# A segmented softmax scan in another form, and mean chunks brought in at another rhythm

## What was changed

In the second node pass, chunk m * 5 // 8 + 4 of the means is loaded at half m instead of m // 2 + 4 at each even half. In the last block the maximum's scan computes max(state, score) + mark, shifted by one position, so that it holds the maximum carried in from the edges before; a single-column operation sets its first column. One subtraction, score minus carried maximum, replaces two subtractions and a minimum; ScalarE splits it into its negative and its positive part and takes both exponentials, the weight into SBUF and the decay factor into a PSUM bank, from which the two sums' scans read it. The step lists of VectorE and ScalarE are put in another order.

```diff
@@ -1067,8 +1067,8 @@
                     first = DUP if m >= HALVES - 2 else 0
                     sp.dma_start(nodes(out, m, m % SLOTS, first), half(m % SLOTS, first)).then_inc(g_store[m % SLOTS], 16)
                 def load_next_means(m, k):
-                    c = m // 2 + 4
-                    if m % 2 == 0 and c < ECH:
+                    c = m * 5 // 8 + 4
+                    if c > (m - 1) * 5 // 8 + 4 - (m == 0) and c < ECH:
                         sp.wait_ge(m_scat[c % 4], 16 * TE * (c // 4))
                         load_means(sp, c)
                 pipelined(sp, HALVES, [(0, load), (2, load_next_means), (5, keep)])
@@ -1395,8 +1395,8 @@
 
 
         i_q, i_x1, i_cont, i_scat = ([sem(f"i_{n}{k}") for k in range(4)] for n in ("q", "x1", "cont", "scat"))
-        i_k, i_kq, i_s, i_mark, i_nb, i_max, i_edge, i_diff, i_cap, i_exp = (
-            sem("i_" + n) for n in ("k", "kq", "s", "mark", "nb", "max", "edge", "diff", "cap", "exp"))
+        i_k, i_kq, i_s, i_mark, i_nb, i_edge, i_max, i_gap, i_cut, i_exp, i_decay = (
+            sem("i_" + n) for n in ("k", "kq", "s", "mark", "nb", "edge", "max", "gap", "cut", "exp", "decay"))
         i_v, i_w, i_sum, i_log, i_rec, i_attn, i_o, i_out, i_first = (
             sem("i_" + n) for n in ("v", "w", "sum", "log", "rec", "attn", "o", "out", "first"))
 
@@ -1404,12 +1404,12 @@
             fin, x1 = mean_rows, [tiles(b) for b in buf[4:8]]
             qs, oo, ee = ([b[:, 0:CE] for b in q] for q in (spare[0:4], spare[4:8], spare[8:12]))
             ring = hn[0][:, :, :].rearrange("p t f -> p (t f)")
-            mx = [ring[:, k * CE:k * CE + CE + 1] for k in range(4)]
-            dd = [b[:, 0:CE] for b in spare[20:24]]
+            mx, below = ([ring[:, k * CE:k * CE + CE] for k in q] for q in ((0, 1), (2, 3)))
+            gap, above = ([b[:, 0:CE] for b in q] for q in (spare[20:22], spare[22:24]))
             kq, wv = ([b[:, 0:CE] for b in spare[q:q + 2]] for q in (12, 14))
             nb, ll, aa = ([b[:, 0:CE] for b in q] for q in (buf[8:10], buf[10:12], buf[0:4]))
             cont = [b[0:1, q:q + CE // 2].bitcast(bf16) for b, q in ((nmr, 0), (nmr, CE // 2), (rstd, 0), (rstd, CE // 2))]
-            pK, pC, pV = (bank[i] for i in (0, 3, 4))
+            pK, pC, pV, pD = (bank[i] for i in (0, 3, 4, 7))
             pS, pO = bank[1:3], bank[5:7]
 
             @block.gpsimd
@@ -1435,13 +1435,20 @@
             def _(act):
                 def starts(c, k):
                     after(act, i_mark, c)
-                    after(act, i_cap, c, 2)
+                    after(act, i_max, c, 2)
                     nc.scalar.activation(nb[c % 2], pC[:, 0:CE], ACT.Identity, scale=BIG, bias=epsc[:, 3:4]).then_inc(i_nb, 1)
 
+                def cut(c, k):
+                    after(act, i_gap, c)
+                    nc.scalar.activation(below[c % 2], gap[c % 2], ACT.Relu, scale=-1.0)
+                    nc.scalar.activation(above[c % 2], gap[c % 2], ACT.Relu).then_inc(i_cut, 1)
+
                 def exp(c, k):
-                    after(act, i_cap, c)
-                    nc.scalar.activation(ee[k], ee[k], ACT.Exp)
-                    nc.scalar.activation(dd[k], dd[k], ACT.Exp).then_inc(i_exp, 1)
+                    after(act, i_cut, c)
+                    after(act, i_sum, c, 4)
+                    nc.scalar.activation(ee[k], below[c % 2], ACT.Exp, scale=-1.0).then_inc(i_exp, 1)
+                    after(act, i_sum, c, 1)
+                    nc.scalar.activation(pD[:, 0:CE], above[c % 2], ACT.Exp, scale=-1.0).then_inc(i_decay, 1)
 
                 def inverses(c, k):
 
@@ -1455,7 +1462,7 @@
                     after(act, i_o, c)
                     wait_stored(act, i_scat[k], c, k, TE)
                     nc.scalar.copy(fin[k], pO[c % 2][0:TP, :].rearrange("p (t f) -> p t f", t=TE)).then_inc(i_out, 1)
-                pipelined(act, ECH, [(3, exp), (4, inverses), (7, put), (1, starts)])
+                pipelined(act, ECH, [(3, cut), (3, exp), (4, inverses), (1, starts), (7, put)])
 
             @block.tensor
             def _(pe):
@@ -1465,7 +1472,8 @@
 
                 def scores(c, k):
                     after(pe, i_kq, c)
-                    after(pe, i_diff, c, 2)
+                    after(pe, i_gap, c, 2)
+                    after(pe, i_edge, c, 1)
                     nc.tensor.matmul(pS[c % 2][:, 0:CE], blk[:, :], kq[c % 2], start=True, stop=True).then_inc(i_s, 1)
 
                 def marks(c, k):
@@ -1492,7 +1500,6 @@
 
             @block.vector
             def _(dve):
-                nc.vector.memset(mx[0][:, 0:1], 0.0)
                 nc.vector.memset(ll[1], 0.0)
                 nc.vector.memset(oo[3], 0.0).then_inc(i_first, 1)
                 dve.wait_ge(i_first, 1)
@@ -1505,24 +1512,28 @@
                     nc.vector.scalar_tensor_tensor(kq[c % 2], pK[:, 0:CE], cols[:, BK:BK + 1], qs[k],
                                                    ALU.add, ALU.mult).then_inc(i_kq, 1)
 
-                def maximum(c, k):
-                    after(dve, i_s, c)
+                def first(c, k):
+                    s = c % 2
                     after(dve, i_nb, c)
                     after(dve, i_max, c, 1)
-                    if k == 0 and c > 0:
-                        nc.vector.tensor_copy(mx[0][:, 0:1], mx[3][:, CE:CE + 1])
-                    nc.vector.tensor_tensor_scan(mx[k][:, 1:CE + 1], nb[c % 2], pS[c % 2][:, 0:CE],
-                                                 mx[(k - 1) % 4][:, CE:CE + 1] if c else mx[0][:, 0:1], ALU.add, ALU.max).then_inc(i_max, 1)
-
-                def differences(c, k):
+                    if c == 0:
+                        nc.vector.tensor_copy(mx[s][:, 0:1], nb[s][:, 0:1]).then_inc(i_edge, 1)
+                    else:
+                        nc.vector.scalar_tensor_tensor(mx[s][:, 0:1], pS[1 - s][:, CE - 1:CE], mx[1 - s][:, CE - 1:CE],
+                                                       nb[s][:, 0:1], ALU.max, ALU.add).then_inc(i_edge, 1)
+
+                def maximum(c, k):
+                    s = c % 2
+                    after(dve, i_s, c)
+                    after(dve, i_edge, c)
+                    nc.vector.tensor_tensor_scan(mx[s][:, 1:CE], pS[s][:, 0:CE - 1], nb[s][:, 1:CE], mx[s][:, 0:1],
+                                                 ALU.max, ALU.add).then_inc(i_max, 1)
+
+                def gaps(c, k):
+                    s = c % 2
                     after(dve, i_max, c)
-                    nc.vector.tensor_tensor(dd[k], mx[k][:, 0:CE], mx[k][:, 1:CE + 1], ALU.subtract)
-                    nc.vector.tensor_tensor(ee[k], pS[c % 2][:, 0:CE], mx[k][:, 1:CE + 1], ALU.subtract).then_inc(i_diff, 1)
-
-                def cap(c, k):
-
-                    after(dve, i_diff, c)
-                    nc.vector.tensor_tensor(dd[k], dd[k], nb[c % 2], ALU.min).then_inc(i_cap, 1)
+                    after(dve, i_cut, c, 2)
+                    nc.vector.tensor_tensor(gap[s], pS[s][:, 0:CE], mx[s], ALU.subtract).then_inc(i_gap, 1)
 
                 def weigh(c, k):
                     after(dve, i_exp, c)
@@ -1534,15 +1545,16 @@
                     s = c % 2
                     after(dve, i_sum, c, 1)
                     after(dve, i_log, c, 2)
-                    nc.vector.tensor_tensor_scan(ll[s], dd[k], ee[k], ll[1 - s][:, CE - 1:CE], ALU.mult, ALU.add)
+                    after(dve, i_decay, c)
+                    nc.vector.tensor_tensor_scan(ll[s], pD[:, 0:CE], ee[k], ll[1 - s][:, CE - 1:CE], ALU.mult, ALU.add)
                     after(dve, i_w, c)
-                    nc.vector.tensor_tensor_scan(oo[k], dd[k], wv[s], oo[(k - 1) % 4][:, CE - 1:CE],
+                    nc.vector.tensor_tensor_scan(oo[k], pD[:, 0:CE], wv[s], oo[(k - 1) % 4][:, CE - 1:CE],
                                                  ALU.mult, ALU.add).then_inc(i_sum, 1)
 
                 def attend(c, k):
                     after(dve, i_rec, c)
                     nc.vector.tensor_tensor(aa[k], oo[k], aa[k], ALU.mult).then_inc(i_attn, 1)
-                pipelined(dve, ECH, [(1, times), (2, maximum), (5, attend), (2, differences), (3, weigh), (2, cap),
+                pipelined(dve, ECH, [(2, first), (1, times), (2, maximum), (5, attend), (2, gaps), (3, weigh),
                                      (3, accumulate)])
```

## The computation

```python
h = relu(layernorm(x))
x = x + elu(batchnorm(concat(h, agg) @ W2 + b2))    # agg: mean of the edge features per target
h = relu(layernorm(x))
scores = einsum('ehd,ehd->eh', q[dst], k[src]) / 4  # q, k, v: projections of h
ex = exp(scores - segment_max(scores, dst)[dst])
alpha = ex / (segment_sum(ex, dst)[dst] + 1e-16)
x = x + segment_sum(alpha[:, :, None] * v[src], dst) @ Wo.T + bo
```

## Baseline

| what | value |
|---|---|
| median of the timed runs | 2009.91 us |
| the profiled execution's own time | 2018.34 us |
| its span in the profile | 2016.6 us |
| VectorE (DVE) busy | 1774.9 us, 88% |
| GpSimd (POOL) busy | 1336.8 us, 66% |
| ScalarE (ACT) busy | 1486.7 us, 74% |
| last block: scans on DVE, L1514, L1537, L1539 | mean 1246, 1251, 1232 ns, 50 of each |
| last block: L1519, L1520, L1525, L1544 on DVE | mean 671, 670, 667, 652 ns, 50 of each |
| last block: scatters on POOL, L1189 | 313.7 us busy, mean 1569 ns, 200 of them; 160.8 us idle before them |
| last block: L1443, L1444 on ACT | mean 619, 608 ns, 50 of each |

### Its profile

The page is one execution under the profiler, slowest core; times in us unless marked ns, Lnnn a source line. Parts: engine busy times, 40 slices in busy tenths (PEclk is TensorE's granted clock), DMA queues, the critical chain, the costliest instruction groups (busy, mean ns, idle before and its releaser), DMA issues. The chain is left out here.

```text
span 2016.6 us, 30375 instructions
## 1 busy us (share of the span) xinstructions
PE 1532.9 (76%) x7418; PEld 961.8 (48%) x7418; DVE 1774.9 (88%) x5331; ACT 1486.7 (74%) x3215; POOL 1336.8 (66%) x1010
## 2 busy tenths in 40 slices
PE   2888888832699996899999994777777677776762
PEld 1777777700465664555555552444444233333331
DVE  5999999789787873999999994999999599999990
ACT  2999999876455554999999993999999445554440
POOL 3766666468788852865555566888884048888887
PEclk9999999955799998999999997999999899999985
DMA  5999999589799974899999986788887334433421
GB/s 159 293 290 288 288 290 286 178 297 353 249 305 286 312 222 143 267 311 306 305 310 309 306 278 166 211 229 231 227 231 197 102 88 105 104 99 89 109 72 36
DMA packets 294162, 450.07 MB, mean 223 GB/s; under 512 B 83614, under 2 KB 197380, under 8 KB 287716
## 3 DMA queue, kind: packets, MB, share of 16 engines
q1 hardware_dynamic: 157490, 296.30, 48.2%
q10 hardware_dynamic: 56498, 89.70, 13.6%
q0 software_dynamic: 80000, 62.14, 12.9%
HBM read 244.71 MB, written 205.20 MB: 223 GB/s over the span
## 5 line engine op out<-in xcount | busy, mean ns | idle before, releaser
L1189 POOL DMA_INDIRECT out_rows<-gram,scai x200 | 313.7, 1569 | 160.8 <-ACT gram L1457 100.8
L434 POOL DMA_INDIRECT mean_d<-gram,scai x200 | 245.8, 1229 | 204.6 <-issue 103.2
L407 POOL DMA_INDIRECT bufs<-in_x,srci x200 | 242.2, 1211 | 138.8 <-issue 80.0
L1033 POOL DMA_INDIRECT gram<-mean_d,srci x200 | 272.6, 1363 | 75.5 <-issue 65.2
L1154 PE MATMUL bank<-bufs,w2s 128*128 128x512 f32 x392 | 216.2, 633 | 31.7 <-DVE bufs L1098 31.2
L614 PE MATMUL bank<-hn 128*128 128x129 f32 x1568 | 192.1, 281 | 55.8 <-ACT hn L579 53.1
L614 PEld LDWEIGHTS bank<-hn 128*128 128x128 f32 x1568 | 182.7, 195 | 67.2 <-ACT hn L579 64.3
L676 POOL DMA_INDIRECT xa<-in_x,dsti x104 | 135.6, 1304 | 59.9 <-issue 31.1
L676 POOL DMA_INDIRECT hn<-in_x,dsti x96 | 125.2, 1304 | 34.3 <-issue 33.1
L1161 PEld LDWEIGHTS bank<-ident,bufs 128*128 128x128 f32 x784 | 97.7, 141 | 104.5 <-issue 101.8
L1098 DVE SCALAR_TENSOR_TENSOR bufs<-bank,bn,bufs 128x512 f32<-128x512 f32 x196 | 143.9, 734 | 0.1
(11 more groups left out here) (259 smaller groups left out, 4395.8 us busy)
## 6 DMA issues: line engine op xcount, KB each, us to landing
mean_d<-xp ACTq DMA_DIRECT2D x25, 2000.0 KB
xa<-in_x SPq DMA_DIRECT2D x25, 1024.0 KB, 6.9
xa<-in_x SPq DMA_DIRECT2D x50, 512.0 KB, 6.4
xp<-in_x SPq DMA_DIRECT2D x24, 1024.0 KB, 7.1
xp<-in_x SPq DMA_DIRECT2D x48, 512.0 KB, 6.2
out_rows<-xa SPq DMA_DIRECT2D x48, 512.0 KB
out_rows<-xp SPq DMA_DIRECT2D x48, 512.0 KB
hs_d<-bufs SPq DMA_DIRECT2D x50, 250.0 KB
```

The lines of the kernel that those rows point to most:

```text
L407: nc.gpsimd.indirect_dma_start(dest[k][:, t, :], None, table[:, :], bass.IndirectOffsetOnAxis(ap=index[:, col:col + 1], axis=0)).then_inc( ...
L434: nc.gpsimd.indirect_dma_start(mean_d[:, :], bass.IndirectOffsetOnAxis(ap=scai[:, col:col + 1], axis=0), mean_rows[c % 4][:, t, :], None, ...
L1033: nc.gpsimd.indirect_dma_start(mean_rows[c % HF][:, t, :], None, mean_d[:, :], bass.IndirectOffsetOnAxis(ap=srci[:, col:col + 1], axis=0)) ...
L1189: nc.gpsimd.indirect_dma_start(out[:, :], bass.IndirectOffsetOnAxis(ap=scai[:, col:col + 1], axis=0), rows[k][:, t, :], None, bounds_check ...
```

## On the chip

Change in run time: -3.8%.

The changed kernel takes 1931.85 us, the median of four runs (1928.93 to 1947.57), beside 2010.89 us for the kernel before (2007.32 to 2013.39, four runs): a ratio of 0.9624, 95% interval 0.957 to 0.9678, or 79 us less by the medians. (The ratios here go by all runs of a kernel; the two medians alone give 0.9607.) The profiled execution took 1928.93 us.

The account below looks back on a forecast made before the run. GpSimd's 200 scatters in the last block were taken to set the end: first scatter at 1630, 302 us of scatters, 14 for waits and hand-overs, 2 for landing, giving 1948 us; it predicted 1940 us, range 1922 to 1966.

Parts of the forecast that it names:

- GpSimd sets the end, and VectorE never pauses: Last block, before the change: GpSimd's 200 scatters, issued from 1636.6 to 2010.3 us, set the end; VectorE has no pause.
- The long scatters are waits for the two scans with both operands in SBUF: Last block: scatters of some 3.8 us, against 1.2 for most, wait for two back-to-back scans reading only SBUF.
- One such wait in every turn, three scatters a turn: Last block, before: each VectorE turn of 7.09 us holds one long wait and three scatters, though a chunk needs four.
- 302 us of scatters after the change: Last block: free of waits, a scatter costs 1.19 plus 0.31 us, so 200 take about 302 us against some 375.
- VectorE's turn 6.1 us: Last block: the turn loses two operations and gains a one-column one of about 0.15 us, from 7.09 to 6.1 us.
- 14 us of waits on the last product with two SBUF operands and at hand-overs: Last block: 14 us added to the scatters for waits on the one remaining two-SBUF-operand product and for hand-over gaps.
- First scatter 6 us earlier by six shorter turns: Last block: the first scatter, six turns into the block, comes 6 us earlier, at 1630 us.
- 2 us for landing: End of the program: 2 us added after the scatters for landing.
- The node pass gives nothing: Second node pass: gain of zero, as VectorE is busy throughout a 50 us stretch and last stores hold the next block.
- The other side, 2014 us: Scans still hold GpSimd, ScalarE's list delays VectorE to 7.1 us a turn, node-pass transfers cost 4 us; slower: chance 0.02.

## Looking back

### Why the prediction was right

The main cause of the 79 us lies in the last block, and it has two halves. GpSimd's 200 scatters, which set the end of the program, no longer stand still while VectorE runs operations with both operands in SBUF; and VectorE's turn, the work of one chunk, became short enough for the faster scatters to have their data in time. From the first to the last start the scatters took 373.7 us before and 301.0 after. VectorE's 49 turns took 350.9 us before and 293.6 after, which is 57 of these 73 us; the other 15 are what GpSimd fell behind VectorE meanwhile, 22.8 us before and 7.4 after. GpSimd follows the shorter turn to the end only with an operand in PSUM: with the decay factor back in SBUF VectorE's turns took 297.7 us and the scatters 326.4. Runs that took one part each bear it out:

| last block | time, us | ratio (95%) | 200 scatters, us | longest, us | VectorE turn, us |
|---|---|---|---|---|---|
| before | 2010.89 | | 373.7 | 3.78 | 7.16 |
| before, decay factor in PSUM | 1979.62 | 0.9879 (0.9818 to 0.994) | 348.3 | 1.84 | 7.04 |
| new form, decay factor in SBUF | 1959.6 | 0.9784 (0.9734 to 0.9834) | 326.4 | 2.77 | 6.07 |
| the same and two idle operations, one operand in PSUM | 1988.15 | 0.9916 (0.9885 to 0.9946) | 352.7 | 2.34 | 7.15 |
| the same and two idle operations, both in SBUF | 2010.35 | 1.0032 (1.0008 to 1.0056) | 375.9 | 3.78 | 7.18 |
| the whole change | 1931.85 | 0.9624 (0.957 to 0.9678) | 301.0 | 1.74 | 5.99 |

The turn is the time from the first to the last maximum scan by 49. The times were taken in three sessions, in which the kernel before had medians from 2008.36 to 2010.89 us; the ratios are each to that of its own session.

- *GpSimd sets the end, and VectorE never pauses.* Right for GpSimd: before, it waited for data five times in the whole block, 99.6 us ahead of the first scatter and 1.2 us in all the others, and the last scatter closed the program. VectorE did pause once in the middle of the block, for 4.77 us, and it was the scatters that held it up: ScalarE's copy into the scatters' source waited 8.78 us for a scatter to land, the start marks (L1439), which stand behind the copy in ScalarE's list, came late, and so did VectorE, which needs them for its next maximum scan:

```profile
1858.23 0.59 ACT L1457 COPY gram<-bank 125x512 f32<-125x512 f32 x1 [8.78 <-DMA out_rows<-gram,scai]
...
1858.72 0.68 ACT L1439 ACTIVATE bufs<-bank,epsc 128x500 f32<-128x500 f32 x1
...
1859.49 0.15 DVE L1513 COPY hn<-hn 128x1 f32<-128x1 f32 x1 [4.77 <-issue]
```

- *The long scatters are waits for the two scans with both operands in SBUF.* Right in its core. With the decay factor in PSUM and, beside it, only its semaphores changed, the longest scatter fell from 3.78 to 1.84 us at nearly the same turn (7.04 us, before 7.16, of which the pause makes 0.1). But it is not those two scans alone: the minimum just ahead of them also has both operands in SBUF, and the 3.77 us scatter, starting within it, waits for all three. Two idle operations with both operands in SBUF brought the 3.77 us scatters and the old time back; with one operand in PSUM the kernel took 22 us less at the same turn. The Trainium skill says on the page "SBUF — State Buffer", under "Who interferes with whom", that GpSimd's SBUF ports are VectorE's second pair, that an instruction of VectorE with two SBUF inputs contends with one of GpSimd that reads SBUF, and that one with at most one SBUF input outside the two-port modes doesn't. By that rule a PSUM operand frees the scatter, and the traces agree: 1.19 us beside scans with a PSUM operand, up to 3.78 beside those without.
- *One such wait in every turn, three scatters a turn.* Wrong for most of the block: that was read off one turn at 1800 us. Only ten of the 200 scatters take 3.8 us, those from 1787 to 1851 us, and only in 15 of the 44 full turns, counted from one scan L1537 to the next, do just three scatters start. The prediction's own numbers speak against it: at three to a turn of 7.09 us, 200 scatters would take some 473 us and not 373.7. In most turns four scatters fit, two of them with short waits (1.52 and 1.96 us), as these rows of the kernel before show, in which L1537 and L1539 are the two scans:

```profile
1645.19 1.52 POOL L1189 DMA_INDIRECT out_rows<-gram,scai  x1 [0.30 <-issue]
1645.56 1.26 DVE L1537 TENSOR_TENSOR_SCAN bufs<-hn,bufs,xp 128x500 f32<-128x500 f32 x1
...
1646.73 1.24 DVE L1539 TENSOR_TENSOR_SCAN xa<-hn,xa,xp 128x500 f32<-128x500 f32 x1
...
1647.01 1.96 POOL L1189 DMA_INDIRECT out_rows<-gram,scai  x1 [0.30 <-issue]
...
1649.28 1.19 POOL L1189 DMA_INDIRECT out_rows<-gram,scai  x1 [0.31 <-issue]
...
1650.77 1.21 POOL L1189 DMA_INDIRECT out_rows<-gram,scai  x1 [0.30 <-issue]
...
1652.28 1.51 POOL L1189 DMA_INDIRECT out_rows<-gram,scai  x1 [0.30 <-issue]
```

  After VectorE's pause, which ends at 1859 us, four fit in nearly every turn again. The prediction's sum was not hurt, since it went by the measured time of all scatters and not by the turn.
- *302 us of scatters after the change.* Right: 301.0 from first to last start, 302.1 to the end of the last.
- *VectorE's turn 6.1 us.* Right: 5.99 on average; the one-column operation takes 0.22 us (the estimate had 0.15) and overlaps the next.
- *14 us of waits on the last product with two SBUF operands and at hand-overs.* This term was mis-sized: the mean scatter is 1193 ns, 6 ns above the median, about 1 us in all, and GpSimd stood idle after its first scatter for little more than its usual 0.3 us between two.
- *First scatter 6 us earlier by six shorter turns.* Mis-sized too: from the first maximum scan to the first scatter it takes 31.9 us instead of 35.1, 3.2 less.
- *2 us for landing.* Mis-sized: from the end of the last scatter on GpSimd to the end of the program it takes 5.1 us, as before the change. These two misses together take back some 6 us of the 13 by which the waits were put too high; that the 1940 us predicted lie only 8 above the measured median is in part such luck.
- *The node pass gives nothing.* Right: the new rhythm alone gave 2008.83 us beside 2008.36.
- *The other side, 2014 us, by scans that go on holding GpSimd up and a longer ScalarE list.* Neither came: ScalarE has 38.5 us of work in a 50 us stretch of the last block, VectorE is at work for all of it, and no scatter waits long.

The two halves of the gain meet different limits. With PSUM alone VectorE's 7.04 us turn becomes the limit and GpSimd waits 46 times for data; with the shorter turn alone the scatters fall behind again. By the ratios they save 1.2% and 2.2% each, and both together 3.8%; with intervals of some half a percent either way, it isn't shown that together they save more than the sum.

### What to carry to other kernels

Where GpSimd issues indirect transfers on the path that sets the end, look on the timeline at what VectorE runs beside each transfer that is longer than the shortest one; where it is an operation with both operands in SBUF, let ScalarE or TensorE leave one of them in PSUM, at no cost in VectorE's own time here (with nothing but the decay factor moved to PSUM, the two scans took 1.24 and 1.22 us, before 1.25 and 1.23). Count such operations by how many stand in a row, since a transfer that comes up in the first can wait for the whole row. And look at more than one turn: with the decay factor in SBUF, scatters slipped through for twenty turns and then waited in each of the next fourteen. A count over all turns, as of the scatters above 3 us, tells whether one turn stands for the block.

### What the runs showed of the hardware that was not expected

A scatter can slip in where one scan with two SBUF operands ends and the next begins: with the new form and the decay factor in SBUF, the scatters beside the scans took 1.26 us at most between 1690 and 1752 us, and at 1757 us 2.40 and then 2.76, though they started at the same place in the scan to 0.01 us. The scans beside them take 1.23 to 1.25 us in either stretch, so only GpSimd pays. Why a scatter gets through at one seam and at another waits for the whole row stays open: in the kernel before, one that started 0.22 us into the minimum took 1.52 us early on, and one that started 0.21 us into it 3.77 us later.

Parts of the program that a change doesn't touch still moved between executions: the second node pass began at 777.6 us in one trace and at 768.0 in another, and the last block's first maximum scan at 1601.5 and, with the same code up to there, at 1587.9. So 13 of the 89 us between two single profiles were chance, and the medians are 79 us apart.
